# First graph layer: preparation interleaved youngest batch first, its constants built one stage earlier, loads reordered

## What was changed

`SEL` and `SUM` are built in `l0_industry` instead of `l0_prepare`, by the same six GpSimd instructions, ahead of its casts. The small loads for later stages go out after the second adjacency tile and no longer after the eighth; the load of `X` goes out after the fifth tile; the store of the 16-bit transpose goes out after the seventh tile and no longer waits for those loads. In `l0_prepare` each time step takes the youngest batch first, on every engine; `project_ht` moves from step 2 to 4 and its copy from 4 to 7; the coefficient transposes (`coefs`) from 15 to 16; their copy and store from 15 to 17.

```diff
-def l0_prepare(nc, w, X, st, SEL, SUM):
-    PHASES, LAG, LANES = 16, 5, 4
+def l0_prepare(nc, w, X, st):
+    PHASES, LAG, LANES = 18, 5, 4
...
             for time in range(PHASES + LAG * (B - 1)):
-                for b in range(B):
+                for b in reversed(range(B)):
                     for step in steps.get(time - LAG * b, ()):
                         step(b, b % LANES)
...
-                flow({12: (move_hi,), 13: (move_lo,), 15: (store_c,)})
+                flow({12: (move_hi,), 13: (move_lo,), 17: (store_c,)})
...   (GpSimd, start of l0_prepare; the same lines are added to l0_industry)
-                pool.memset(SEL[:, :, :], 0.0).then_inc(pro["sel"], 1)
-                pool.memset(SUM[:, :], 0.0).then_inc(pro["sel"], 1)
-                pool.wait_ge(pro["sel"], 2)
-                for k in range(2):
-                    pool.affine_select(out=SEL[:, :, :], in_=SEL[:, :, :], ...
-                    pool.affine_select(out=SUM[:, :], in_=SUM[:, :], ...
-                    pool.wait_ge(pro["sel"], 4 + 2 * k)
...   (ScalarE)
-                flow({1: (slope,), 3: (alpha,), 4: (copy_ht,), 6: (copy_alpha,), 9: (edge_exp,), 10: (edge_tanh, spread_agg),
-                      11: (beta,), 13: (coef_exp,), 15: (copy_coefs,)})
+                flow({1: (slope,), 3: (alpha,), 6: (copy_alpha,), 7: (copy_ht,), 9: (edge_exp,), 10: (edge_tanh, spread_agg),
+                      11: (beta,), 13: (coef_exp,), 17: (copy_coefs,)})
...   (TensorE)
-                flow({0: (nodes,), 2: (project_ht,), 5: (alpha,), 7: (gather,), 8: (agg, project_gate), 10: (edge,),
-                      11: (edge_score,), 15: (coefs,)})
+                flow({0: (nodes,), 4: (project_ht,), 5: (alpha,), 7: (gather,), 8: (agg, project_gate), 10: (edge,),
+                      11: (edge_score,), 16: (coefs,)})
...   (l0_industry, SyncE; "later" is the list of loads, X now its last)
+                later.append((X[:, :, :, :], w["x"]))
                 for t in range(NT):
                     if t >= 2:
                         sp.wait_ge(S["neg"], t - 1)
                         sp.wait_ge(S["deg"], t - 1)
                     sp.dma_start(adj[:, t % 2, :], w["adj"][:, t, :]).then_inc(adj_loaded[t % 2], 16)
-                for dst, src in later:
-                    sp.dma_start(dst, src).then_inc(later_loaded, 16)
+                    if t == 1:
+                        for dst, src in later[:-1]:
+                            sp.dma_start(dst, src).then_inc(later_loaded, 16)
+                    if t == NT // 2:
+                        dst, src = later[-1]
+                        sp.dma_start(dst, src).then_inc(later_loaded, 16)
+                    if t == NT - 2:
+                        sp.wait_ge(adj_cast, NT)
+                        sp.dma_start(w["adjT16"].rearrange("p (t n) -> p t n", n=N), adjH[:, :, :]).then_inc(adj_stored, 16)
                 sp.wait_ge(later_loaded, 16 * len(later))
-                sp.wait_ge(adj_cast, NT)
-                sp.dma_start(w["adjT16"].rearrange("p (t n) -> p t n", n=N), adjH[:, :, :]).then_inc(adj_stored, 16)
                 sp.wait_ge(adj_stored, 16)
```

More of the change, by code:

```diff
@@ L257, in l0_prepare @@
         psH = m.ps("psHt", [P, N])
-        pro = {k: m.sem("l0_" + k) for k in ("ones", "avec", "L_ps", "masks", "avb", "sel")}
+        pro = {k: m.sem("l0_" + k) for k in ("ones", "avec", "L_ps", "masks", "avb")}
         S = {k: m.sem("l0_" + k) for k in (
@@ L561, in coefs, with l0_industry @@
                     last.then_inc(S["cT_ps"], 1)
-                flow({0: (nodes,), 2: (project_ht,), 5: (alpha,), 7: (gather,), 8: (agg, project_gate), 10: (edge,),
-                      11: (edge_score,), 15: (coefs,)})
-def l0_industry(nc, w, X, st, adjT, IND):
+                flow({0: (nodes,), 4: (project_ht,), 5: (alpha,), 7: (gather,), 8: (agg, project_gate), 10: (edge,),
+                      11: (edge_score,), 16: (coefs,)})
+def l0_industry(nc, w, X, st, adjT, IND, SEL, SUM):
     PARTS = 4
@@ L593, in l0_industry @@
         adj_cast, adj_stored, later_loaded = m.sem("adj_cast"), m.sem("adj_stored"), m.sem("l0_later_loaded")
-        S = {k: m.sem("ind_" + k) for k in ("ones", "y_ps", "y", "peak", "c_ps", "bound", "pow2", "unsc", "sc", "hi", "lo",
+        S = {k: m.sem("ind_" + k) for k in ("ones", "sel", "y_ps", "y", "peak", "c_ps", "bound", "pow2", "unsc", "sc", "hi", "lo",
                                             "neg", "deg", "deg1", "rdeg", "back", "ps", "ready")}
@@ L608, in _ @@
                     sp.dma_start(adjT[:, part, :], w["adjT"][:, part, :]).then_inc(adjT_loaded[k], 16)
[L609 to L614, removed]
+                later = [(st["WT2"][:, 0:D], w["W0T"]), (st["WT2"][:, D:P], w["W0T"]),
                          (st["wvec"][:, 0:1], w["a_node"]), (st["wvec"][:, 1:2], w["a_gn"]), (st["wvec"][:, 2:3], w["a_ge"]),
@@ L621, in _ @@
                               (st["h_neg"][:, :, h, :], w["H"][:, cols(h, NT // 2), :])]
-                for dst, src in later:
-                    sp.dma_start(dst, src).then_inc(later_loaded, 16)
+                later.append((X[:, :, :, :], w["x"]))
+                for t in range(NT):
+                    if t >= 2:
+                        sp.wait_ge(S["neg"], t - 1)
+                        sp.wait_ge(S["deg"], t - 1)
+                    sp.dma_start(adj[:, t % 2, :], w["adj"][:, t, :]).then_inc(adj_loaded[t % 2], 16)
+                    if t == 1:
[7 more added lines that the diff above has]
+                        sp.dma_start(w["adjT16"].rearrange("p (t n) -> p t n", n=N), adjH[:, :, :]).then_inc(adj_stored, 16)
                 sp.wait_ge(later_loaded, 16 * len(later))
-                sp.wait_ge(adj_cast, NT)
-                sp.dma_start(w["adjT16"].rearrange("p (t n) -> p t n", n=N), adjH[:, :, :]).then_inc(adj_stored, 16)
                 sp.wait_ge(adj_stored, 16)
@@ L631, in _ @@
                 pool.memset(ones[:, :], 1.0).then_inc(S["ones"], 1)
+                pool.memset(SEL[:, :, :], 0.0).then_inc(S["sel"], 1)
+                pool.memset(SUM[:, :], 0.0).then_inc(S["sel"], 1)
+                pool.wait_ge(S["sel"], 2)
+                for k in range(2):
+                    pool.affine_select(out=SEL[:, :, :], in_=SEL[:, :, :], compare_op=ALU.not_equal, fill=1.0 / SPLIT,
+                                       base=-E * k, pattern=[[-1, E], [0, D]], channel_multiplier=1).then_inc(S["sel"], 1)
+                    pool.affine_select(out=SUM[:, :], in_=SUM[:, :], compare_op=ALU.not_equal, fill=1.0,
+                                       base=-D * k, pattern=[[-1, D]], channel_multiplier=1).then_inc(S["sel"], 1)
+                    pool.wait_ge(S["sel"], 4 + 2 * k)
                 for t in range(NT):
@@ L1126, in layer0 @@
                   hT_neg=m.sb("hT_neg", [P, HALF]), h_neg=m.sb("h_neg", [P, NT // 2, 2, E]))
+        SEL = m.sb("SEL", [P, E, D], F16)
+        SUM = m.sb("SUM", [P, D])
         with ExitStack() as inner:
@@ L1129, in layer0 @@
             adjT = mi.sb("adjT0", [P, NT, N])
-            l0_industry(nc, w, X, st, adjT, IND)
+            l0_industry(nc, w, X, st, adjT, IND, SEL, SUM)
         st["hT"] = m.sb("hT", [P, B, N])
@@ L1134, in layer0 @@
         st["aggP"] = m.sb("aggP", [P, B, E // 2])
-        SEL = m.sb("SEL", [P, E, D], F16)
-        SUM = m.sb("SUM", [P, D])
-        l0_prepare(nc, w, X, st, SEL, SUM)
+        l0_prepare(nc, w, X, st)
         l0_edges(nc, st, gP, SEL, SUM, X[:, :, :, :].rearrange("p (k t) b f -> p k (t b f)", k=4))
```

## What the kernel has to compute

```python
def _L0_gnn_ref(x, H, adj, nhid, W, W_ind, a_node, a_gn, a_ge, fcW, fcb, av):
    h = x @ W
    maskEN = H.T
    s = leaky_relu(h @ a_node, 0.2)
    alpha = softmax(where(maskEN > 0, s, NEG))              # per edge, over nodes
    agg = einsum('ben,bnf->bef', alpha, h)
    beta = sigmoid((h @ a_gn) + (agg @ a_ge))               # node x edge
    all_he = elu(beta * h + (1 - beta) * agg)
    deg = maximum(adj.sum(-1), 1.0)[:, None]
    industry = einsum('nm,bmf->bnf', adj / deg, x @ W_ind)
    se = tanh(elu(agg) @ fcW + fcb) @ av
    coefs1 = softmax(where(H > 0, se, NEG))                 # per node, over edges
    g = einsum('bne,benf->bnf', coefs1, all_he)
    ...                                                     # industry and g mixed
```

## Baseline

| | kernel before |
|---|---|
| time, median of 3 | 3234.36 us |
| profiled execution | 3234.4 us, span 3232.6 us |
| TensorE, VectorE, ScalarE, GpSimd busy over the span | 81%, 77%, 73%, 63% |
| `l0_industry`: last VectorE work ends; next stage begins | 9.0 us idle before 76.29 us; 76.2 us |
| `l0_prepare`: first node matmul (L505); last store issued (L294) | 81.69 us; 196.64 us |
| `l0_edges`: first matmul | 201.00 us |
| TensorE waiting for scaled coefficients (L560, from GpSimd L330), 8 batches | 11.5 us |
| L362 on VectorE, batches 1 to 3 | 0.69, 0.96, 0.88 us |

### Its profile

One profiled execution on the slowest core, in us unless ns is written; L12 is line 12 of the kernel. 1 busy time (PEld: TensorE's weight loads), 2 busy tenths in 40 slices (PEclk: granted clock), 3 DMA queues, 4 the chain that ended last, 5 costly groups with the idle time before them and its releaser, 6 DMA issues. The chain is left out here.

```text
span 3232.6 us, 57155 instructions
## 1 busy us (share of the span) xinstructions
PE 2632.6 (81%) x14644; PEld 1349.2 (42%) x14644; DVE 2501.7 (77%) x4244; ACT 2352.3 (73%) x2995; POOL 2025.4 (63%) x1092
## 2 busy tenths in 40 slices
PE   6756666666848999999999999999996885977985
PEld 3321111111334555555555555555553553534553
DVE  5579999999677788888888888888875996344666
ACT  1458888888548888888888888888884773223665
POOL 1259999999737777777777777777770001013665
PEclk9669999999859999999999999999998997986998
DMA  5158777888419999999999999999992000000000
GB/s 191 27 133 213 209 210 208 210 209 208 114 21 179 182 183 183 184 183 183 183 184 183 183 182 184 183 183 183 184 181 33 1 0 29 1 1 17 10 1 27
DMA packets 1147078, 433.26 MB, mean 134 GB/s; under 512 B 1106304, under 2 KB 1109504, under 8 KB 1145984
## 3 DMA queue, kind: packets, MB, share of 16 engines
q1 hardware_dynamic: 1147008, 432.39, 63.2%
HBM read 153.30 MB, written 6.29 MB: 49 GB/s over the span
## 5 line engine op out<-in xcount | busy, mean ns | idle before, releaser
L1348 POOL TENSOR_TENSOR Ln<-Z,Hn 128x1024 f16<-128x1024 f32 x512 | 1092.9, 2135 | 352.7 <-ACT Hn L1508 350.2
L1557 DVE CUSTOM_DVE_ANT_0 Z<-psS,neg 128x1024 f32<-128x1024 f32 x512 | 625.6, 1222 | 180.7 <-PE psS L1393 156.9
L1498 ACT ACTIVATE Z<-Z,nb,TS 128x1024 f32<-128x1024 f32 x512 | 630.8, 1232 | 128.4 <-DVE nb L1567 127.1
L829 POOL TENSOR_TENSOR X<-elu,cc 128x1024 f32<-128x1024 f32 x256 | 602.9, 2372 | 48.5 <-DVE elu L889 26.2
L1508 ACT ACTIVATE Hn<-Z 128x1024 f16<-128x1024 f32 x512 | 541.2, 1057 | 55.9 <-ACT Z L1498 43.1
L1393 PE MATMUL psS<-XT,GT 128*128 (+1 forms) x2048 | 529.1, 381 | 4.5 <-DVE mx L1557 2.0
L1409 PE MATMUL psAtt<-EH,XP 128*128 128x512 f16 x1024 | 389.7, 381 | 72.0 <-DMA EL<-Ln 70.4
L1410 PE MATMUL psAtt<-EL,XP 128*128 128x512 f16 x1024 | 389.0, 380 | 0.0
L910 ACT ACTIVATE elu<-v,aggP 128x1024 f32<-128x1024 f32 x256 | 294.0, 1149 | 76.7 <-DVE v L881 74.2
L844 PE MATMUL psB<-BS,SEL 128*128 (+1 forms) x512 | 160.5, 396 | 224.4 <-DVE v L881 218.4
L881 DVE SCALAR_TENSOR_TENSOR v<-hT,aggP,psB 128x1024 f32<-128x1024 f32 x256 | 325.7, 1272 | 11.5 <-PE psB L844 11.4
(11 more groups left out here) (322 smaller groups left out, 4527.0 us busy)
## 6 DMA issues: line engine op xcount, KB each, us to landing
cc<-coef_rows SPq DMA_DIRECT2D x512, 256.0 KB, 4.0
EH<-Hn SPq DMA_TRANSPOSE x512, 3.3
EL<-Ln SPq DMA_TRANSPOSE x512, 3.3
adjT<-in_adjT SPq DMA_DIRECT2D x4, 1024.0 KB, 12.0
adjn<-in_adj SPq DMA_DIRECT2D x8, 512.0 KB, 3.6
X<-in_x SPq DMA_DIRECT2D x2, 2048.0 KB, 8.0
gP<-in_xT SPq DMA_DIRECT2D x8, 256.0 KB, 5.3
adjT<-adjH SPq DMA_DIRECT2D x1, 2048.0 KB
```

Of the source, the lines that this page charges most:

```text
L829: pool.tensor_tensor(out=y[:, k, :], in0=el[:, k, :], in1=cc[:, k, :], op=ALU.mult)\
L1348: pool.tensor_tensor(out=Ln[:, r, :], in0=Z[:, r, :], in1=Hn[:, r, :], op=ALU.subtract)\
L1498: act.activation(Z[:, r, :], Z[:, r, :], ACT.Exp, bias=nb[:, r:r + 1], scale=TS[q][:, 0:1], accum_out=rs[q][:, t:t + 1]).then_inc(S["exps" ...
L1557: dve.tensor_tensor_reduce(out=Z[:, r, :], in0=psS[t % 2][:, :], in1=neg[:, t, :], scale=1.0, scalar=LOWEST, op0=ALU.add, op1=ALU.max, acc ...
```

## Timing with the edit

Change in run time: -0.79%.

The changed kernel took 3208.99 us in the median of four runs (3203.39 to 3213.84) against 3234.56 us before: a ratio of 0.9921, 95% interval 0.9900 to 0.9942, or 25.6 us less. The profiled execution of the changed kernel is one of its two slower ones, 3213.18 us with a span of 3211.4 us, so the two traces account for 21.2 us, not for 25.6. The runs of the changed kernel spread over 10 us, those of before over 2.

What follows compares the result with a forecast made beforehand. The remaining batch rhythm was taken as bounded by TensorE, about 12.4 us at half clock and 7 at full. Savings of 4.5 + 5 + 14 = 23.5 us gave 3211 us, range 3199 to 3222.

Steps and rivals of the forecast that it cites:

- The end of the industry stage: Before the preparation: issuing the 16-bit transpose's store before the last adjacency tile takes 4 to 5 us off VectorE's 9.0 idle.
- The start of the preparation: First batch's VectorE work: building SEL earlier removes about 3 + 3 us, costs perhaps 1 us in industry; net 5 us.
- The rhythm: Steady time per batch in the preparation: from 13.33 to 10.5 to 11 us, 14 us over five to six periods.
- the ring: Preparation: TensorE's coefficient transposes wait for VectorE and GpSimd, VectorE for the edge score behind them; cutting it saves 2.5 us per batch.
- the two added steps: End of the preparation: the schedule's two extra time steps cost nothing while the pipeline drains.
- The way in which it would have been slower: Preparation: fresher results stretch batches to about 16 us, X load delays adjacency 5 us; some 3245 us; slower by over 0.2% 0.02.

## Afterwards

### Why the prediction was right

The changed kernel is at 0.9921 of the time before, 25.6 us less, and the main cause is in three parts, each shown by taking it out of the changed kernel. With the old schedule of the preparation (oldest batch first, old steps) the ratio is 0.9951, 0.30% or 9.7 us more. With the loads and the store in their old order it is 0.9957, 11.6 us more, of which the traces show 7.6 to 8.0 as a later start of the preparation. With SEL and SUM built in the preparation again it is 0.9946, 8 us more, and the preparation lasts 117.3 us instead of 109.2 or 106.7. Each of these three differences is uncertain by about 0.2% of the whole, 7 us, and together they come to 29 us and not 25.6, so their order of size is not settled. That each is a saving is shown, for the SEL part by the stretched instructions in the traces more than by the time. Within the schedule it is the order, youngest batch first, that does it: with that alone and the old steps the kernel took 3206.7 us, with the shifted steps alone and the oldest batch first 3222.7 us, against 3218.2 us with neither.

**The sum, forecast at 4.5 + 5 + 14 = 23.5 us.** That it came so near to 25.6 us is in part luck. The traces give 6.05 us at the end of the industry stage, about 7.5 at the start of the preparation and 8.0 in the rest of it: two terms were too small by 4 us together, the third too large by 6. The remaining 4.4 us of the 25.6 are the distance between the profiled execution (21.2 us less) and the median.

**The end of the industry stage, forecast at 4 to 5 us.** The store of the 16-bit transpose was issued only when all loads for later stages had landed, and VectorE stood idle for 9.0 us. The mechanism was right and the size too small. The preparation starts at 70.24 instead of 76.29 us, 6.05 us earlier (in the other profiles with the new order of loads at 68.63 to 70.05). I had taken off half the idle time for the last adjacency tile, whose load stands behind the store; VectorE waited 1.31 us for it, and 1.22 us stay idle at the barrier.

**The start of the preparation, forecast at 5 us.** GpSimd wrote SEL while VectorE prepared the first batch. Rows of the kernel before and of the one with SEL put back show what it does: avec takes 3.35 us beside the memset and 0.47 without it; the masked maximum 3.85 us beside the affine select and 0.69 without it. The conversion of the mask h_neg, 3.20 us beside a select and 0.42 without it, I had left out of the sum. The Trainium skill, SBUF — State Buffer, section "SBUF: two separate sides", says that VectorE and GpSimd share one pair of ports under an exclusive lock, which a VectorE instruction wants in a two-port performance mode, and also with two SBUF inputs if the GpSimd instruction reads SBUF. This trace agrees: the avec pair, 3.35 us, ended with the memset, and the masked maximum, which reads two SBUF tiles, ended 0.5 us after the select that reads SEL, while the maximum over PSUM just before it took its usual 0.68 us. In which mode avec ran, no run shows. The cost that I feared on the other side, 1 us in VectorE's scale chain, did not come: the first matmul of the industry product started at 37.30 us, against 37.21 before, since GpSimd had finished SEL and SUM at 15.3 us, ahead of its first cast. From the start of the stage to the node matmul of batch 2 it took 25.67 us before and 18.20 after, 7.5 us less. It is 18.17 us with the old schedule too, so this saving is not the schedule's.

**The rhythm, forecast at 10.5 to 11 us per batch and 14 us in all.** This is the mis-sized term. The forecast said that, oldest first, TensorE held the younger batches' work behind coefficient transposes that waited for VectorE and GpSimd, that VectorE waited for the edge score behind that work, and that the new schedule cuts this ring. One turn lasted 13.34 us, and with the old schedule put back and all else as changed the distance of two batches returned to 12.91 us. But the new schedule gave 11.71 us, against a mean of 12.92 before: a saving of 1.2 us per batch and not 2.5, 6.0 us in five distances, and 2.0 us more behind the last batch's node matmul. (Held against the trace with the old schedule put back it is 7.7 us in this profile of the changed kernel and 10.3 in the other.) Three things are in the gap. First, the base of 13.33 us was one distance at a granted clock of 0.50, 0.4 us above the mean. Second, TensorE still waits about 3 us per batch: 1.8 in the mean for the copy of u, which in VectorE's order stands behind a younger batch's masked maximum and an older one's logits, 0.7 for the copy of alpha, 0.5 for the tanh. Before, it waited 1.9 us for the copy of u and only 0.8 for the scaled coefficients; the forecast named this second wait and not the larger first, which stayed. VectorE's wait for the edge score, 21.3 us in the five distances, is gone as forecast, but 21.4 us of waiting for ScalarE's copy of the node scores stand in its place. Third, the clock: the batches ran at a granted clock of 0.65 to 1.00, and the distance was 12.17 us at 0.66, 11.93 at 0.77 and 9.83 at 1.00; I had counted on more of them at the full 2.4 GHz.

**How much of the rhythm is the clock.** In the full rhythm before, the distance hardly knew the clock (13.33 us at 0.50, 12.87 at 0.77; only the distance of batches 2 and 3, while the pipeline still filled, was 12.00 at 0.77), as the ring had slack on TensorE. At an equal granted clock of 0.77 the new schedule saves 0.9 us per batch (12.87 against 11.93). A clock that rose by itself is ruled out as the cause: with the old schedule put back and a mean granted clock of 0.70 the rhythm stayed at 12.91 us, and with youngest first at nearly the same clock, 0.73, it was 11.87 and 11.84 us (in the two kernels with SEL or the loads put back). Yet the saved time is not idle time of TensorE. Over the five distances it was outside its busy time for 13.4 us before and 14.8 after, and busy for 51.2 and 43.8 us: the old ring took up what a faster clock gives as waiting, the new order lets it through. The clock itself was higher with the new order, 0.73 to 0.87 in five traces with youngest first and 0.65 to 0.70 in three with oldest first. Why it was higher, and on which engine the order matters, the runs leave open.

**That the two added steps cost nothing at the end.** This held. From the last batch's node matmul to the first matmul of the edges it took 32.46 us against 34.43 before. With the steps unshifted it took 37.05 us, in a run whose rhythm was shorter (10.53 us) and whose time was the same, so the shift moved time between the two ends without gaining any.

**The way in which it would have been slower.** Youngest first might have made TensorE wait for fresher results. It does, by up to 2.03 us for the copy of u, but it waited up to 2.7 us there before too. The 16 us per batch did not come. The nearest to it is the shift alone with the oldest batch first, at 13.97 us.

### What to carry to other kernels

In a software pipeline over batches on engines that run in order, look at what stands behind the one instruction that waits for the longest chain of other engines: if it is the oldest batch's last step and comes first, all younger work is held up behind it. Taking the youngest batch first lets that chain run under work that is ready (here about 1 us of 13 per batch), while moving the waiting step later in the same order did not help. Look also at the other waits of that engine: here the larger one stayed. At a barrier between stages, ask which transfer ends last and what its issue waits for; and build constants on GpSimd where VectorE works from PSUM or waits for loads, not beside its SBUF work.

### What the runs showed of the hardware

The spread between executions of one program was larger than expected. The changed kernel's runs lay between 3203 and 3215 us, and its two profiles differ by 3.9 us in stages whose instructions are the same. The Trainium skill, TensorE: Matmul & The Clock Gate, section "What's actually happening", says that in runs of the same kernel different numbers of matmuls run before the clock first rises. The traces fit that: the granted clock of the first 10 us of the preparation was 0.66 in one profile of the changed kernel and 0.80 in the other, with the same instructions ahead of them.

VectorE and GpSimd also meet in the steady rhythm. In the changed kernel a cast of VectorE lasted 1.15 us beside a subtraction of GpSimd and the scaling of alpha 1.03 us beside another, in each batch distance; in the kernel before, where GpSimd was idle beside them, they took 0.43 and 0.48 us, and a small VectorE instruction of usually 0.22 us lasted 1.11 us beside GpSimd's scaling.

In the kernel before, TensorE was busy for 12.07 of 13.33 us of a batch in the records and had a granted clock of 0.50 there, and in the batch after the next it was busy for 8.94 of 12.87 us and had 0.77. So a busy share of 90% in this view is no sign of the full clock: at half clock the same matmuls last longer (a node group 1.97 us against 1.08).
